# A gated expert layer on one core: a new order for the opening, the chunk loop and the passage to the expert units

## The chip, the cores and the metric

The kernel runs on one core of a Trainium2 chip. The time is the device time of one execution in microseconds (us). Five engines work beside each other: TensorE (PE; its weight loads are listed as PEld), VectorE (DVE), ScalarE (ACT), GpSimd (POOL) and SyncE (SP, which only issues DMAs here). Each takes its instructions in program order and waits on semaphores.

## The reference

`x` is 128 batches x 32 steps x 256. Everything is float32.

```python
q_emb = relu(cond @ W3 + b3)                    # 128 x 256
h = relu(((32 * x + x.sum(1)) * q_emb) @ W2 + b2)   # 4096 tokens x 256
scores = softmax(h @ gate_weight.T)             # 64 adapters
# top 6 of 64 per token; gathered through inv_mapping to 8 experts x 8 adapters;
# scalar = sum per expert; soft = softmax over the 8 of an expert, zeros left out
for f in range(8):                              # expert, w = soft[:, f]
    xe = h + w @ muW[f].T
    gate = silu(fused(xe, gW, gqa, gqb, gs, w)); up = fused(xe, uW, uqa, uqb, us, w)
    y += scalar[:, f] * fused(gate * up, dW, dqa, dqb, ds, w)
# fused(x, W, a, b, s, w) = x @ W.T + s * sum_k w_k (x @ a_k.T) @ b_k.T
out = x + y + (silu(h @ shg.T) * (h @ shu.T)) @ shd.T   # shared expert, inner width 352
```

## The kernel before

Tokens lie along the free axis in 8 chunks of 512 (`NCH` = 8, `CH` = 512), features on the partitions in two halves (`KH` = 2). Products that must be exact to float32 are made from a rounded high part and a low rest (`hs`, `SGs`, `SDs`, `W_even`), three fp32r products for one.

**Opening.** SP and ACT load x of chunk 0, W3, W2 (`w2_in`), the shared weights (`sg_in`, `sd_in`) and the constants. PE makes q_emb, DVE the first x times q (`xq`), PE `h_products(0)`. ACT and POOL split the shared weights into high and low (`boot_hi`, `boot_lo`), DVE turns `inv_mapping` into a 0/1 matrix (`onehot`), then DVE and ACT make chunk 0's h in two halves (L866 to L878).

**Chunks.** `phase1(c)` is written out for c = 0 to 7 on each engine, with the order by hand. For chunk c, PE does `shared_up(c, 0)`, which also holds the router's logits, `groups_to_rows(c - 2)`, `shared_down(c - 1, 1)`, `logits(c)`, `weights_to_rows(c - 1)`, `h_products(c + 2)`, `gather(c - 1)`, `shared_up(c, 1)`, `shared_down(c, 0)`. `shared_up(c + 1, 0)` waits for `shared_mul(c, 1)`, DVE's product of ACT's `shared_silu` with PSUM. DVE also does `h_sums`, `h_total`, `h_low`, `select` (top 6), `weights`, `group_totals` and `groups`; ACT the two activation tables' work (Silu, Exp) and copies; POOL `x_times_q`, the low parts (`shared_low`, L1132), expert 0's `fold(0)`, its `piece` by chunk, and zero fills. `xq` has one buffer, so `x_times_q(c)` waits for `h_products(c - 1)`.

**Passage.** Each engine's loop over `steps` yields first with `prev is None`: chunk 7's routing is finished while unit 0 begins. A unit is an expert and a chunk, 64 in all. SP loads the unit's rows of weights back from scratch memory (`load_unit`, `load_gate_rows`), ACT, DVE and POOL make its activations, PE does `adapters_in`, `gate_up`, `down_adapter`, `down`. `store(c)` on SP writes a chunk's routing rows to scratch; DVE ends its passage on

```python
                    g_adapters(1, 1)
                    dve.wait_ge(soft_out, 64 * NCH)
```

that is, on the landing of all 32 stores. `g_high(1)` and `g_products(1)` prepare expert 1.

**Units.** The other 63 units run in loops of the same body: `adapters_in(next)`, `down_adapter(prev)`, `gate_up(cur)`, `down(prev)` on PE.

Of the kernel before, what the change touches and what calls it, by code (L numbers as in the profile page):

```python
# [69 lines left out]
TINY = 1.0e-30  # L70
GONE = -3.0e38
# [36 lines left out]
def build(nc, xT, condT, W3, vecs, consts, inv, boot, raw_d, scale_d, outT):  # L108
# [3 lines left out]
    with ExitStack() as ctx:  # L112
# [3 lines left out]
        def carve(arena, sizes):  # L116
# [34 lines left out]
        (xq_, W2f, RLs, _, wsel, ex, rep, lg, sS, mS, wTs, top, nm, sm, rs, gs, vs, _, z, st, sTs) = carve(  # L151
            FA, [KH * CH, KH * H, CH, 2 * CH, TT * E, TT * E, TT * E, TT * E, CH, CH, TT * E,
                 *small, 2 * CH - TT * E - sum(small) - TT * E - TT * (E + F), TT * E, TT * (E + F), CH])
        xq = xq_.rearrange("p (k t) -> p k t", k=KH)
        lg, ex, rep, wsel, z, st, top = (v.rearrange("p (j e) -> p j e", j=TT)
                                         for v in (lg, ex, rep, wsel, z, st, top))
        W3s, cTs, invs = sS[:, 0:H], sS[:, H:H + BATCH], z[:, 0, :].bitcast(I32)
        invf, invn = ex[:, 0, :], ex[:, 1, :]
# [27 lines left out]
        def pairs(names):  # L186
            return [[sem(n + "_even"), sem(n + "_odd")] for n in names.split()]

        (q_in, consts_in, x_in, w2_in, sg_in, sd_in, split_in, raw_in, soft_out, y_out) = sems(
            "q_in consts_in x_in w2_in sg_in sd_in split_in raw_in soft_out y_out")  # L190
# [40 lines left out]

        block = ctx.enter_context(nc.Block())
# [3 lines left out]
        def _(sp):  # L236
            sp.dma_start(y[:, :, 0:CH], xT[:, :, 0:CH]).then_inc(x_in, 16)
            sp.dma_start(W3s, W3).then_inc(q_in, 16)
            sp.dma_start(W2f.rearrange("p k m -> p (k m)"), boot[:, BW2:BSG]).then_inc(w2_in, 16)
            sp.dma_start(SGraw.rearrange("p (k m) -> p k m", k=KH),  # L240
# [3 lines left out]
            def load_x(c):  # L244
                sp.wait_ge(x_in, c * 16)
# [28 lines left out]
            sp.wait_ge(boot_hi, 2)  # L274
            sp.wait_ge(boot_lo, 2)
            load_split(0)
            load_rest(0)
            with sp.Fori(3, 6) as c:
                load_x(c)
# [4 lines left out]
            def store(c):  # L284

                sp.wait_ge(sT_cp, c + 1)
                sp.dma_start(soft_d[bass.ds(c * (E + F), E + F), :], sTs[0:E + F, :]).then_inc(soft_out, 16)
                sp.wait_ge(s_hi, c + 1)
                sp.dma_start(packed_d[bass.ds(c * 3 * E, E), :], f32(sfs[0:E, 0, :])).then_inc(soft_out, 16)
                sp.dma_start(packed_d[bass.ds(c * 3 * E + 2 * E, E), :], f32(sfs[0:E, 0, :])).then_inc(soft_out, 16)  # L290
                sp.wait_ge(s_lo, c + 1)
                sp.dma_start(packed_d[bass.ds(c * 3 * E + E, E), :], f32(sfs[0:E, 1, :])).then_inc(soft_out, 16)
# [17 lines left out]
            def load_unit(n, fold=None, more=None):  # L310
# [12 lines left out]
                if fold is not None:  # L323
                    with sp.If(more):
# [6 lines left out]
                             ).then_inc(scl_in[n.p], 16)  # L331
                sp.wait_ge(adp_ok[n.p], n.same)
# [11 lines left out]
            for prev, cur, nxt, (t, _j), more in steps(sp):  # L344
                if prev is None:
# [4 lines left out]
                    load_unit(cur)  # L350
                    load_unit(nxt)
# [26 lines left out]
        def _(pe):  # L378
# [9 lines left out]

            pe.wait_ge(q_in, 16 * 3)
            for m in range(KH):  # L390
                mm = product(PS[:, 2, m * BATCH:(m + 1) * BATCH], [(W3s[:, m * P:(m + 1) * P], cTs)])
            mm.then_inc(q_mm, 1)

            def h_products(c, halves=None):
# [16 lines left out]
            h_products(0, (h0_mm, h_mm))  # L411
            pe.wait_ge(consts_in, 16 * 2)
            pe.wait_ge(onehot_ok, 1)
            pe.wait_ge(boot_hi, 2)
            pe.wait_ge(boot_lo, 2)
# [29 lines left out]
            def logits(c):  # L445

                pe.wait_ge(rl_cp, c + 1)
                pe.wait_ge(lg_ok, c)
                for j in range(TT):
# [11 lines left out]
            def gather(c):  # L461

                pe.wait_ge(wT_cp, c + 1)
                for j in range(TT // 2):
# [24 lines left out]
            def phase1(c):  # L489
                shared_up(c, 0)  # L490
                if c == 0:
                    h_products(1)
# [15 lines left out]
                if c == 0:  # L508
                    h_products(2)
# [784 lines left out]
```

## Time and profile before

| | |
|---|---|
| time, median of 3 runs | 907.06 us (905.22 to 907.11) |
| the profiled execution's own time | 908.17 us |
| its span, first to last instruction | 906.4 us |
| PE busy | 859.0 us, 95% |
| DVE, ACT, POOL busy | 674.0, 576.1, 249.2 us |
| mean granted clock of TensorE | 0.985 |

The profiled execution took 908.17 us, 1.11 us above the median. 1.8 us of it lie outside the span. A granted clock of 1.00 is 2.4 GHz, 0.50 is 1.2 GHz. PE is the busiest engine; what it is not busy, 47 us, lies mostly in the first 60 us and around 155 to 200 us.

### The profile page before, as it was taken

The numbers are of one execution on the slowest core, as the hardware profiler recorded it, in microseconds if no ns is written. First come the engines' busy times: TensorE is split into PE (matmuls) and PEld (weight loads), VectorE is DVE, ScalarE is ACT, GpSimd is POOL, SyncE is SP. The second block draws the span as 40 slices with busy tenths as digits, with TensorE's granted clock in tenths as the row PEclk, the third lists the DMA queues.
The fourth block names the chain that finished last, engine by engine and source line by source line (L and its number), as shares of the span: only waits on it lengthen the run. The fifth ranks groups of instructions, "written<-read, shape, count | busy, mean of one in ns | idle before, by whom it ended". The sixth has DMA issues, their size and how long they took to land.

```text
span 906.4 us, 14201 instructions
## 1 busy us (share of the span) xinstructions
PE 859.0 (95%) x3572; PEld 666.4 (74%) x3572; DVE 674.0 (74%) x1043; ACT 576.1 (64%) x970; POOL 249.2 (27%) x245
## 2 busy tenths in 40 slices
PE   4789998799999999999999999999999999999996
PEld 2456666588868887788788877887788778877884
DVE  3477876577777777777777787777777777777775
ACT  2347676666656666666666666666666666666663
POOL 2255543322232222322232223221322132211110
PEclk9799999899999999999999999999999999999999
DMA  6201114322242223222322232223222322212234
GB/s 223 96 1 42 31 43 140 112 72 71 71 138 79 72 71 121 92 73 73 119 87 74 76 119 86 73 76 122 78 77 75 125 77 74 81 62 73 73 95 152
DMA packets 44533, 79.21 MB, mean 87 GB/s; under 512 B 9120, under 2 KB 10656, under 8 KB 43488
## 3 DMA queue, kind: packets, MB, share of 16 engines
q1 hardware_dynamic: 41344, 68.97, 24.6%
q10 hardware_dynamic: 3168, 10.01, 3.1%
q8 instruction: 8, 0.13, 0.1%
q14 instruction: 13, 0.11, 0.0%
HBM read 70.44 MB, written 8.52 MB: 87 GB/s over the span
## 4 chain that ended last, share of the span: by engine, by line
PE 83%; DVE 5%; issue 3%; DMA 2%; ACT 2%; SPq 2%; POOL 0%; ACTq 0%; DVEq 0%; POOLq 0%
PE ps L382 83%; DMA arena_r<-packed_scratch 1%; ACT arena_f L612 1%; DVE arena_f L829 1%; DMA arena_f<-in_boot 1%; ACT arena_r L612 1%; DMA raw<-in_raw 1%; PE ps L450 1%; DVE arena_f L895 0%; DVE arena_f L885 0%; DVE arena_f L1061 0%; SPq L327 0%; DVE arena_f L929 0%; SPq L264 0%; DVE arena_f L918 0%
## 5 line engine op out<-in xcount | busy, mean ns | idle before, releaser
L612 ACT ACTIVATE arena_r<-arena_f 64x512 fp32r<-64x512 f32 (+2 forms) x472 | 298.1, 632 | 164.8 <-DVE arena_f L1052 67.5
L382 PE MATMUL ps<-h_split,arena_r 128*128 (+1 forms) x960 | 253.0, 402 | 11.1 <-DVE arena_f L885 6.2
L1190 POOL TENSOR_TENSOR arena_f<-arena_f 128x512 f32<-128x512 f32 x64 | 89.4, 1397 | 530.6 <-ACT arena_f L802 530.6
L382 PEld LDWEIGHTS ps<-h_split,arena_r 128*128 128x128 f32 x960 | 180.6, 190 | 60.0 <-issue 11.2
L382 PE MATMUL ps<-h_split,W_even 128*128 (+1 forms) x768 | 201.0, 397 | 0.3
L382 PE MATMUL ps<-arena_r 128*128 128x512 f32 (+1 forms) x736 | 192.3, 398 | 7.6 <-POOL arena_r L1132 3.0
L382 PEld LDWEIGHTS ps<-h_split,W_even 128*128 128x128 f32 x768 | 145.1, 189 | 36.3 <-issue 3.4
L382 PEld LDWEIGHTS ps<-arena_r 128*128 128x128 f32 (+1 forms) x736 | 138.6, 189 | 41.3 <-issue 6.6
L382 PE MATMUL ps<-arena_r,W_even 128*128 128x512 f32 (+1 forms) x640 | 165.9, 396 | 1.3 <-DMA arena_r<-packed_scratch 1.3
L382 PEld LDWEIGHTS ps<-arena_r,W_even 128*128 128x128 f32 (+1 forms) x640 | 120.9, 189 | 29.9 <-issue 1.7
L612 ACT ACTIVATE arena_f<-ps 64x512 f32<-64x512 f32 (+3 forms) x104 | 58.5, 562 | 93.5 <-PE ps L382 86.3
L1055 DVE TENSOR_TENSOR arena_r<-arena_f,arena_r 64x512 fp32r<-64x512 f32 x64 | 50.9, 795 | 45.0 <-ACT arena_r L612 45.0
L1015 DVE TENSOR_TENSOR y<-y,ps 128x1024 f32 (+1 forms) x64 | 77.6, 1213 | 1.9 <-PE ps L382 1.8
L1063 DVE TENSOR_TENSOR arena_r<-arena_f,arena_r 128x512 fp32r<-128x512 f32 x64 | 44.3, 693 | 44.7 <-ACT arena_r L612 44.7
L1037 DVE TENSOR_TENSOR arena_r<-arena_f,arena_r 64x512 fp32r<-64x512 f32 x64 | 43.8, 684 | 44.8 <-ACT arena_r L612 44.8
L1032 DVE TENSOR_TENSOR arena_f<-ps,arena_f 64x512 f32<-64x512 f32 x64 | 43.6, 681 | 12.1 <-ACT arena_f L612 11.0
L1007 DVE TENSOR_TENSOR arena_r<-arena_f,arena_r 64x512 fp32r<-64x512 f32 x64 | 44.5, 695 | 6.1 <-ACT arena_r L612 4.0
L1035 DVE TENSOR_TENSOR arena_f<-arena_f 64x512 f32<-64x512 f32 x64 | 43.7, 683 | 5.5
L1001 DVE TENSOR_TENSOR arena_f<-ps,arena_f 128x512 f32<-128x512 f32 x64 | 43.9, 686 | 5.0 <-issue 2.4
L1052 DVE TENSOR_TENSOR arena_f<-ps,arena_f 64x512 f32<-64x512 f32 x64 | 44.5, 695 | 2.2
L382 PE MATMUL ps<-arena_f 128*128 128x512 f32 (+1 forms) x68 | 35.8, 677 | 10.8 <-DMA arena_f<-in_W 5.8
L1061 DVE TENSOR_TENSOR arena_f<-ps,arena_f 128x512 f32<-128x512 f32 x64 | 44.3, 692 | 2.0
(92 smaller groups left out, 811.5 us busy)
## 6 DMA issues: line engine op xcount, KB each, us to landing
arena_f<-soft_scratch SPq DMA_DIRECT2D x128, 256.0 KB, 3.4
arena_r<-packed_scratch SPq DMA_DIRECT2D x192, 48.0 KB
arena_f<-soft_scratch SPq DMA_DIRECT2D x64, 128.0 KB
raw<-in_raw ACTq DMA_DIRECT2D x6, 1026.0 KB, 4.8
y<-in_xT SPq DMA_DIRECT2D x8, 512.0 KB, 3.9
out_T<-y SPq DMA_DIRECT2D x8, 512.0 KB, 3.8
packed_scratch<-arena_r SPq DMA_DIRECT2D x24, 128.0 KB
scales<-in_scale ACTq DMA_DIRECT2D x6, 384.0 KB, 5.3
```

The source lines that it names most:

```text
L382: mm = pe.matmul(out, lhsT, rhs, start=first and n == 0, stop=last and n == len(parts) - 1)
L612: return act.activation(out, in_, ACT.Copy)
L1001: dve.tensor_tensor(ap, pa, wexp[n.p], ALU.mult).then_inc(ap_ok[n.p], 1)
L1007: dve.tensor_tensor(Vg[n.p][u, :], ap[g, :], f32(Vg[n.p][g, :]), sub).then_inc(vg_lo[n.p], 1)
L1015: dve.tensor_tensor(yc, yc, pY, ALU.add).then_inc(y_add[n.p], 1)
L1035: dve.tensor_tensor(adp[0:KR, :], adp[0:KR, :], wdn[n.p][0:KR, :], ALU.mult).then_inc(adp_ok[n.p], 1)
L1037: dve.tensor_tensor(Rlo[n.p][0:KR, :], adp[0:KR, :], f32(Rhi[n.p][0:KR, :]), sub).then_inc(ad_lo[n.p], 1)
L1052: dve.tensor_tensor(mC[TAILS, :], pC[TAILS, :], sC[TAILS, :], ALU.mult).then_inc(mulC[n.p], 1)
L1055: dve.tensor_tensor(Rlo[n.p][TAILS, :], mC[TAILS, :], f32(Rhi[n.p][TAILS, :]), sub).then_inc(loC[n.p], 1)
L1061: dve.tensor_tensor(mA, pB, sA, ALU.mult).then_inc(mulA[n.p], 1)
L1063: dve.tensor_tensor(Alo[n.p], mA, f32(Ahi[n.p]), sub).then_inc(loA[n.p], 1)
L1190: pool.tensor_tensor(sA, sA, scl[cur.p], ALU.mult).then_inc(scA[cur.p], 1)
```

## The change

- **Loads.** x of chunk 1 is loaded ahead of the shared weights (`x1_in`), chunks 2 and 3 are asked for ahead of SP's wait for the split weights.
- **Zero products.** `keep_warm` runs 10 products of 128x128 zeros on PE as soon as `RLs` is cleared, and 8 after the product for q_emb.
- **Two buffers for x times q**, and h of chunk 1 in banks 2 and 3 of PSUM, so that `h_products(1)` runs before `shared_up(0, 0)`; `h_products(2)` follows it, `h_products(3)` goes ahead of `logits(1)`.
- **Work moved between engines.** The bias of chunk 0's sums and the negated maximum (`nm`) go from DVE to ACT. The shared gate weights are split in two halves. `gather_matrix` (the 0/1 matrix) goes from ahead of chunk 0's h to the end of DVE's chunk 0, and now stands ahead of `h_low(2)`.
- **Chunks.** `groups(c - 1)` goes behind `shared_mul(c, 1)`. In chunks 1 and 6 the gather goes behind `shared_up(c, 1)`, on ACT the exponentials of the groups behind the second Silu. In chunk 7 ACT does the second Silu and its copy ahead of `logits_exp(7)`, and DVE does `shared_mul(7, 1)` and `g_gate_up` ahead of `weights(7)` and `groups(6)`.
- **Passage.** PE begins with `adapters_in(0)`, `shared_down(7, 1)`, `adapters_in(1)`, and does chunk 7's weights, gather and rows later. SP leaves the loads for the down side (`load_down_weights`) behind the gate rows; ACT makes unit 0's wide Silu ahead of `group_rows(7)` and its activations ahead of unit 1's adapters, and issues the last chunk's stores itself at the end (`store_rows(act, 7)`).

```diff
@@ sync
+            sp.dma_start(y[:, :, CH:2 * CH], xT[:, :, CH:2 * CH]).then_inc(x1_in, 16)
...
-            load_x(1)
             load_x(2)
+            load_x(3)
...
-                    load_unit(cur)
-                    load_unit(nxt)
+                    load_unit(cur, down=False)
+                    load_unit(nxt, down=False)
                     store(NCH - 3)
                     next_split(1)
                     next_rest(1)
                     load_gate_rows(cur)
                     load_gate_rows(nxt)
+                    sp.wait_ge(wT_mm, NCH)
+                    load_down_weights(cur)
+                    load_down_weights(nxt)
+                    store(NCH - 2)
                     load_fold(1)
-                    store(NCH - 2)
-                    store(NCH - 1)
@@ tensor
+            def keep_warm(n):
+                for _ in range(n):
+                    product(PS[:, 7, 0:P], [(RLs[:, 0:P], RLs[:, 0:P])])
+            pe.wait_ge(rl_zero, 1)
+            keep_warm(WARM[0])
             pe.wait_ge(q_in, 16 * 3)
...
+            keep_warm(WARM[1])
...
             h_products(0, (h0_mm, h_mm))
+            h_products(1)
...
                 if c == 0:
-                    h_products(1)
+                    h_products(2)
...
+                if c == 1:
+                    h_products(3)
                 logits(c)
...
+                if 2 <= c and c != NCH - 2:
                     gather(c - 1)
                 shared_up(c, 1)
+                if c in (1, NCH - 2):
+                    gather(c - 1)
                 shared_down(c, 0)
...
-                    weights_to_rows(NCH - 1)
                     adapters_in(cur, True)
-                    gather(NCH - 1)
-                    groups_to_rows(NCH - 2)
                     shared_down(NCH - 1, 1)
                     adapters_in(nxt, False)
+                    weights_to_rows(NCH - 1)
+                    groups_to_rows(NCH - 2)
                     gate_up(cur, True, starting=True)
+                    groups_to_rows(NCH - 1)
                     pe.wait_ge(sT_cp, NCH)
                     g_products(1, pG)
@@ scalar
+                act.wait_ge(top_ok, c + 1)
+                act.activation(nm, top[:, :, 0], ACT.Copy, scale=-1.0).then_inc(nm_ok, 1)
...
                 if c == NCH - 1:
                     g_high(0, pA)
+                    shared_silu(c, 1)
+                    shared_high(c, 1)
+                    logits_exp(c)
+                    groups_exp(c - 1)
+                    return
...
                 if prev is None:
-                    routed_rows(NCH - 1)
                     adapters_high(cur)
                     adapters_high_again(cur)
+                    routed_rows(NCH - 1)
                     group_rows(NCH - 2)
                     group_rows_high(NCH - 2)
                     groups_exp(NCH - 1)
                     load_silu()
+                    act.wait_ge(s_mul, NB * NCH)
                     tail_silu(cur)
+                    wide_silu(cur)
                     group_rows(NCH - 1)
+                    activations_high(cur)
+                    adapters_high(nxt)
+                    adapters_high_again(nxt)
                     group_rows_high(NCH - 1)
+                    g_high(1)
+                    store_rows(act, NCH - 1)
+                    continue
@@ vector
                 if c == 0:
-                    shared_mul(0, 0)
                     h_sums(1)
                     h_total(1)
+                    shared_mul(0, 0)
+                    h_low(1)
                     select(0)
-                    h_low(1)
+                    h_sums(2)
                     shared_mul(0, 1)
-                    h_sums(2)
                     h_total(2)
+                    gather_matrix()
                     return
...
+                shared_mul(c, 1)
+                if c in (1, NCH - 2):
+                    group_totals(c - 1)
+                if c == NCH - 1:
+                    g_gate_up(0, 0, pA)
                     weights(c)
                 groups(c - 1)
-                shared_mul(c, 1)
...
                 if prev is None:
-                    dve.wait_ge(wT_mm, NCH)
                     adapters_weighted(cur)
-                    group_totals(NCH - 1)
                     adapters_low(cur)
                     shared_add(NCH - 1)
+                    adapters_weighted(nxt)
+                    group_totals(NCH - 1)
                     groups(NCH - 1)
+                    dve.wait_ge(soft_ok, NCH)
+                    activations(cur)
+                    adapters_low(nxt)
+                    g_adapters(1, 1)
+                    dve.wait_ge(soft_out, 64 * NCH)
+                    continue
@@ gpsimd
+            x_times_q(1)
...
-            x_times_q(1)
+            x_times_q(2)
...
                 if c == 0:
-                    x_times_q(2)
-                    fold(0)
                 if c + 3 < NCH:
                     x_times_q(c + 3)
                 if c == 0:
+                    fold(0)
```

## Rows read from the trace of the kernel before

**Rows 1.** The page, part 1: busy time of TensorE, share of the span, instructions.
```profile
PE 859.0 (95%) x3572; PEld 666.4 (74%) x3572; DVE 674.0 (74%) x1043; ACT 576.1 (64%) x970; POOL 249.2 (27%) x245
```
**Rows 2.** Busy time by stretch: length, each engine's us and instructions, granted clock, DMA.
```profile
0.00:60.00 60.00, 39.01 (x99) 22.69 (x99) 29.55 (x58) 20.30 (x43) 19.69 (x25) 0.83 0.37 121
60.00:155.00 95.00, 85.40 (x365) 59.59 (x364) 73.31 (x183) 67.51 (x145) 44.29 (x42) 1.00 0.18 48
...
300.00:890.00 590.00, 588.32 (x2507) 469.71 (x2506) 457.80 (x645) 389.46 (x626) 144.55 (x140) 1.00 0.28 89
```
**Rows 3.** Timeline of TensorE, opening and first chunks: start, us, instruction, idle before.
```profile
9.21 6.59 PE L382 MATMUL ps<-arena_f 128*128 128x512 f32 x8 [2.16 <-DMA arena_f<-in_boot]
20.25 5.34 PE L382 MATMUL ps<-h_split,arena_r 128*128 128x512 f32 x12 [4.46 <-DVE h_split L877]
25.44 3.60 PE L382 MATMUL ps<-arena_f 128*128 128x512 f32 x8
...
35.06 2.47 PE L382 MATMUL ps<-arena_r 96*128 96x512 f32 x6 [2.79 <-issue]
...
52.49 2.77 PE L382 MATMUL ps<-arena_r 128*128 128x512 f32 x6 [2.99 <-POOL arena_r L1132]
...
65.40 3.04 PE L382 MATMUL ps<-h_split,arena_r 128*128 128x512 f32 x12 [0.95 <-DVE arena_f L885]
...
80.50 3.03 PE L382 MATMUL ps<-h_split,arena_r 128*128 128x512 f32 x12 [0.94 <-DVE arena_f L885]
```
**Rows 4.** Busy time and granted clock in two stretches of the opening.
```profile
8.00:12.00 4.00, 2.79 (x4) 1.26 (x5) 2.30 (x7) 1.58 (x2) 0.47 (x1) 1.00 0.76 289
...
20.00:24.00 4.00, 3.75 (x9) 3.00 (x10) 0.00 (x1) 0.00 (x0) 0.00 (x0) 0.50 0.67 208
```
**Rows 5.** The chain that ended last, in the opening: start, us, what.
```profile
2.16 6.71 DMA arena_f<-in_boot
...
16.56 1.36 DVE arena_f L871
```
**Rows 6.** Timelines of VectorE, ScalarE and GpSimd, 33 to 53 us.
```profile
33.86 4.23 DVE L895 TENSOR_SCALAR arena_f<-arena_f 128x4 f32<-128x4 f32 x1
...
33.64 1.28 ACT L678 ACT_TABLE_LOAD   x1
...
34.92 1.91 POOL L1094 TENSOR_TENSOR arena_f<-y,q_emb 128x1024 f32<-128x1024 f32 x1
36.80 1.26 POOL L1100 TENSOR_TENSOR raw<-raw,scales 128x512 f32<-128x512 f32 x1
38.02 0.72 POOL L1102 TENSOR_TENSOR raw<-raw,scales 64x256 f32<-64x256 f32 x1
46.87 1.92 POOL L1094 TENSOR_TENSOR arena_f<-y,q_emb 128x1024 f32<-128x1024 f32 x1 [8.13 <-PE ps L382]
...
51.08 1.26 POOL L1132 TENSOR_TENSOR arena_r<-arena_f,arena_r 128x512 fp32r<-128x512 f32 x1
```
**Rows 7.** Timelines of VectorE and ScalarE at the end of chunk 2.
```profile
78.34 0.41 DVE L925 SCALAR_TENSOR_TENSOR arena_f<-ps,arena_f 128x256 f32<-128x256 f32 x1
...
79.73 0.63 DVE L885 TENSOR_TENSOR arena_f<-ps,arena_f 128x512 f32<-128x512 f32 x1
...
78.20 0.60 ACT L652 ACTIVATE arena_f<-ps 128x512 f32<-128x512 f32 x1 [0.46 <-PE ps L382]
```
**Rows 8.** Timelines of TensorE in the passage, and of VectorE in a unit.
```profile
153.47 0.44 PE L458 MATMUL ps<-consts,arena_f 128*128 128x128 f32 x2 [1.85 <-DVE arena_f L885]
...
173.75 0.49 PE L382 MATMUL ps<-arena_r,a_packed 120*128 120x512 f32 x1 [3.08 <-DMA arena_r<-packed_scratch]
176.38 0.78 PE L382 MATMUL ps<-tail_hi_lo,down_adapter 112*128 112x512 f32 x1 [2.14 <-DVE arena_r L1063]
...
213.28 0.69 DVE L1001 TENSOR_TENSOR arena_f<-ps,arena_f 128x512 f32<-128x512 f32 x1
...
222.54 0.69 DVE L1063 TENSOR_TENSOR arena_r<-arena_f,arena_r 128x512 fp32r<-128x512 f32 x1 [0.70 <-ACT arena_r L612]
```

More of the change, by code:

```diff
@@ L308, in _, with load_unit @@
                 store(c)
-            def load_unit(n, fold=None, more=None):
+            def load_unit(n, fold=None, more=None, down=True):
                 e = real(n.e)
@@ L331, in load_unit, with load_down_weights @@
                              ).then_inc(scl_in[n.p], 16)
+                if down:
+                    load_down_weights(n)
+            def load_down_weights(n):
+                row = soft_d[bass.ds(n.c * (E + F) + real(n.e) * K, K), :]
                 sp.wait_ge(adp_ok[n.p], n.same)
@@ L392, in _ @@
             mm.then_inc(q_mm, 1)
+            keep_warm(WARM[1])
             def h_products(c, halves=None):
                 pe.wait_ge(xq_ok, c + 1)
-                pe.wait_ge(h_lo, c)
+                pe.wait_ge(h_lo, max(c - 1, 0) if c <= 2 else c)
                 for m in range(KH):
                     ms = slice(m * P, (m + 1) * P)
-                    mm = product(PS[:, m, :], [(W2f[:, k, ms], xq[:, k, :]) for k in range(KH)])
+                    mm = product(PS[:, h_banks(c).start + m, :], [(W2f[:, k, ms], xq[c % 2][:, k, :]) for k in range(KH)])
                     if halves is not None:
@@ L771, in next_expert, with wide_silu, activations_high @@
                 act.dma_start(scb[:, :], bass.AP(row.tensor, row.offset, [[0, P], [1, QW + H]])).then_inc(raw_in, 16)
+            def wide_silu(n):
+                act.wait_ge(gA_mm[n.p], n.now)
+                act.wait_ge(mulA[1 - n.p], n.last)
+                act.activation(sA, pA, ACT.Silu).then_inc(silA[n.p], 1)
+            def activations_high(n):
+                act.wait_ge(mulC[n.p], n.now)
+                act.wait_ge(y_mm[n.p], n.same)
+                copy(Rhi[n.p][TAILS, :], mC[TAILS, :]).then_inc(hiC[n.p], 1)
+                act.wait_ge(ad_mm[1 - n.p], n.last)
+                copy(tail2[0:TAIL, :], mC[OWN, :]).then_inc(thiC[n.p], 1)
+                act.wait_ge(mulA[n.p], n.now)
+                copy(Ahi[n.p], mA).then_inc(hiA[n.p], 1)
+                act.wait_ge(loC[n.p], n.now)
+                copy(tail2[OWN, :], f32(Rlo[n.p][OWN, :])).then_inc(tloC[n.p], 1)
             for prev, cur, nxt, (t, _j), more in steps(act):
                 if prev is None:
-                    routed_rows(NCH - 1)
                     adapters_high(cur)
                     adapters_high_again(cur)
+                    routed_rows(NCH - 1)
                     group_rows(NCH - 2)
@@ L799, in _ @@
                 with when(act, t, (16,), more):
[L800 to L813 removed]
+                    wide_silu(cur)
+                    activations_high(cur)
                 if t in (7, 15):
@@ new lines, in _ @@
+                dve.wait_ge(ad_cp[n.p], n.now)
+                dve.wait_ge(ad_hi[1 - n.p], n.last)
+                dve.wait_ge(ad_lo[1 - n.p], n.last)
+                dve.tensor_tensor(adp[0:KR, :], pad[0:KR, :], adc[0:KR, :], ALU.add).then_inc(ad_sum[n.p], 1)
+                dve.wait_ge(ad_sum[n.p], n.now)
+                dve.wait_ge(wdn_in[n.p], n.same * 16 + 16)
+                dve.tensor_tensor(adp[0:KR, :], adp[0:KR, :], wdn[n.p][0:KR, :], ALU.mult).then_inc(adp_ok[n.p], 1)
+                dve.wait_ge(ad_hi[n.p], n.now)
@@ L1064, in _ @@
+                    activations(cur)
                 if t == 7:
@@ L1173, in _ @@
             shared_low(NCH - 1, 1)
+            group_weights(NCH - 2)
             group_rows_low(NCH - 2)
```

291 lines of the change are left out of this document (147 added, 144 removed).

## The prediction

> **What bounds the kernel now.** I read the page first: TensorE is busy for 859 of 906.4 us [rows 1]. The view by stretches says where the rest is: 21 us idle in the first 60, 10 in the next 95, under 2 in the 590 from 300 on [rows 2]. So the units are held by TensorE's own work, and nothing there is touched. What can be won lies in the opening, once per chunk, and in the passage; how much is decided by which wait follows the one removed. For that I read TensorE's timeline, the chain, and the other engines' timelines around each gap.
>
> **The opening before.** W2 lands at 8.87 [rows 5], `h_products(0)` takes 6.59 us and `shared_up(0, 0)` starts at 20.25, 4.46 us after it ended; idle gaps of 2.79, 2.76 (at 40.29) and 2.99 follow until chunk 1 is through, and `shared_up(2, 0)` starts at 65.40 [rows 3]. Two things besides gaps cost time. The same 8 instructions take 6.59 us at 9.21 and 3.60 at 25.44: the first at half speed although the listed clock is 1.00 there (the list has no earlier record), and the listed clock is 0.50 in 20 to 24 [rows 3, 4]. It came back about 5 us after work resumed at 20.25. And small VectorE instructions wait for GpSimd: L895, 128x4, took 4.23 us and ended where the fold's first multiplication (36.80 + 1.26) ended, past three GpSimd instructions [rows 6].
>
> **The opening after, worked forward.** Zero products start at about 1.4 us (after the clear of `RLs`) and last till the weights for q_emb are there at 5.8. So the clock should be at 2.4 GHz by 9.2, when W2 still sets the start of `h_products(0)`: x of chunk 1 takes the place of the shared weights behind W2, of the same 512 KB. 3.6 us at full clock: end 12.8. `h_products(1)` needs `x_times_q(1)` (x at about 10.4, plus 1.91 [rows 6], 12.3): 12.8 to 16.4. Beside it, chunk 0's sums, bias on ACT, totals, copies and low parts at 0.6 to 0.7 us each end at 16.3; the bias no longer takes the 1.36 us of L871 [rows 5]. The split of the shared weights on POOL (after `x_times_q(1)`: 1.2, 1.2, 1.3) ends at 16.4. `shared_up(0, 0)`: 16.5 to 19.6, 3.7 us earlier and 2.1 shorter, with one `h_products` already done. Then `h_products(2)` to 23.2, `logits(0)`, `shared_up(0, 1)` to 26.6, `shared_down(0, 0)` to 28.2.
>
> Next late is VectorE: the bias sum of `h_sums(2)` has two operands in SBUF and meets `x_times_q(3)`, so `shared_mul(0, 1)` ends at 28.8 and `shared_up(1, 0)` runs 28.9 to 32.0. `shared_down(0, 1)` then waits for POOL: `x_times_q(3)` ends at 28.0, the fold 2.0, the zero fills 2.3 (48.79 to 51.08), `shared_low(0, 1)` 1.26 [rows 6]: 33.6. That is the old 2.99 us wait [rows 3], now 1.6.
>
> `gather_matrix`, six short instructions of 1.4 us in all, now stands at 30.1 on VectorE, under the fold, the fills and `shared_low`, and ahead of `h_low(2)`, for which `h_products(3)` waits (ready else at 35.3). At nothing it is covered by the wait for POOL; if the first is held as long as L895 (4.2) and the rest go in the next gaps, `h_low(2)` ends at 36.6 and `h_products(3)` starts at 36.8; if all are held to the end of POOL's row, 37.6. I take 36.8, by the one row that shows such a train.
>
> The row shows a 128x4 instruction held past three GpSimd instructions [rows 6]. The Trainium skill (SBUF — State Buffer, "Who interferes with whom") says that whichever of the two starts first holds the shared port pair for its whole instruction and the other blocks; by it each of the six waits for one instruction, mostly a fill of 0.5 us, `h_low(2)` is done by 35, and the 1.5 us drop out of the sum.
>
> After `h_products(3)` and `logits(1)` (0.6) the chain to `shared_up(2, 0)` is longer than TensorE's own 5.4 us, since no `h_products` lies in it any more: copy 0.4, top 6 0.65, ACT's three waiting copies, negation 0.2, table load 1.28 [rows 6], exponentials 1.4, table and seed 1.5, Silu 0.6, product 0.7: 7.25 us. 36.8 + 3.6 + 0.6 + 7.25 = 48.2 against 65.40: **17.2 us**. Bounds: 46.7 with the matrix free (18.7); 51.0 with it late and the clock fallen in the gaps of 1.6 and 2.3 us around `shared_down(0, 1)` (14.4).
>
> **The chunks.** Starts of chunks 2 to 6 lie 15.1 us apart with 0.95 idle each, all on `shared_mul` [rows 3]. ACT's Silu ends at 78.80, but DVE does `groups` from 78.34 first and multiplies at 79.73 [rows 7]. With `groups` behind, it multiplies at 78.85 and TensorE goes on without the wait. Then `groups` (1.4) and `group_weights` are late: POOL's `shared_low(c, 1)` ends about 3.3 us into the chunk, where `shared_down(c - 1, 1)` wants it at 3.2, so 0.15 comes back. The negated maximum takes 1.14 us off DVE and puts 0.2 on ACT, behind 0.4 us of slack there. The double `xq` buffer frees POOL, nobody waits for that. I take 0.7 per interval, four intervals: **2.8 us** (1.0 if POOL meets DVE worse, 3.4 if the gap is gone). Chunk 6 to 7: the gather's 0.8 wait goes, and the start of chunk 7 then waits longer for ACT's chain of exponentials and Silu, which loses one 0.3 us exponential and gains the negation: 0.1.
>
> **The passage.** Counted from the start of chunk 7. Removed: 1.85 before 153.47, 1.33 on packed rows, 3.08 on them and 2.14 on unit 0's low part [rows 8], 8.4 us. Chunk 7's wait goes since Silu and `shared_mul(7, 1)` are now ahead of the exponentials; the packed rows since SP has fewer loads and no last stores ahead of them; the low part since unit 0's activations stand ahead of unit 1's.
>
> New waits: `adapters_in(1)` needs unit 0's weighted adapters (one bank, `ap_ok`), which DVE makes after `weights(7)` and `groups(6)`. The exponentials end at +16.3, these two at +18.8, the product at +19.5; TensorE is through `shared_down(7, 1)` at +16.3: 3.3 us. About 1 us more before `g_products(1)` and `down_adapter(0)`, at +33.7 (+37.4 before). Then the stores of chunk 7: ACT comes to them after unit 0's activations, unit 1's four adapter copies, `group_rows_high(7)` and `g_high(1)`, issue ends at +39.3, landing at about +41.5, and only then may DVE leave its passage. Behind that wait are queued unit 2's adapters, unit 0's `adp`, and the activations of unit 1, for which TensorE waits in `down_adapter(1)`. From DVE's first to its last instruction of a unit are 9.95 us (213.28 to 223.23 [rows 8]): +51.3. TensorE would be there at +47.8: 3.5 us. Sum of new waits 7.8, against 8.4 removed. `down_adapter(1)` started at +51.3 before too. A gap like the first has let the clock fall each time (2.79, 2.99, 3.08), and half clock for 4 to 5 us costs about 2; before, the same happened behind the 3.08. I take **1.5 us lost** in all, from 4 lost (clock down twice, chain late) to 5 won (no wait on the stores, clock up).
>
> **Sum.** 17.2 + 2.8 + 0.1 - 1.5 = 18.6 us. Against the profiled execution 908.17 - 18.6 = 889.6; that stood 1.1 above the median of 907.06, so the median comes to 888.5.
>
> **Rivals.**
> - *The passage really pays* (0.20): DVE's exit is not last, because ACT reaches the stores early or unit 1 has more room than I count. Its idle sums then fall by up to 5: gain 21 to 25, 882 to 886. For it: TensorE's four gaps there are all aimed at. Against it: the order of ACT's list.
> - *The opening gives back more* (0.22): the matrix held to the end of POOL's row, and the clock down there: gain 13 to 16, 891 to 894.
> - *The zero products do not raise the clock* (0.04), the change not doing what it says: `h_products(0)` at 6.6 us again, 3.3 lost, 892. The six-us run at 9.21 stayed slow to near its end, which speaks a little for it.
> - *Slower* (0.02): the units enter with DVE or ACT behind and never catch up. DVE's 9.95 us fit in 11.1 with 1.15 to spare; it decides if the period grows by 0.3 us, 63 x 0.3 = 19, from there on it ends at 907 or above. DVE's list in the loop is unchanged, so 1.5 us of its work would have to be added by waits.
>
> The forecast itself (886 to 891) has 0.50; 0.02 is left for no change. The range takes in both neighbours, gain 12 to 25: 882 to 895. A change under 0.2% (1.8 us) is no change here. Faster 0.97, same 0.01, slower 0.02.
>
> **What would show it.** After: `h_products(0)` 3.6 us long at 9.2; `shared_up(0, 0)` at 16.5; chunk 2 at 48; starts of chunks 2 to 6 14.4 apart; TensorE idle 3 us behind `shared_down(7, 1)` and again ahead of unit 1's `down_adapter`, with DVE idle before it until the last store lands; unit period 11.1 as before. Wrong if W2 lands later behind the new load, if gaps over 2 us stay in chunk 1, or if DVE leaves the passage early.

## The result and the profile after

The changed kernel takes 893.54 us in the median of 4 runs (892.81 to 895.37), the kernel before 906.55 in the same comparison: ratio 0.9859, 95% interval 0.9845 to 0.9873. Run again on the chip of the last experiments it came to 0.9848 (0.9828 to 0.9868). So 13 to 15 us are won, where 18.6 were forecast: the direction and the range (882 to 895) hold, the likeliest case's own 886 to 891 does not. 893.5 lies in the band of the second rival (891 to 894). The profiled execution took 893.99 us with a span of 892.2, 14.2 below the span before.

The page of the kernel after, part 1: busy time.

```profile
PE 862.0 (97%) x3608; PEld 670.6 (75%) x3608; DVE 663.1 (74%) x1033; ACT 578.5 (65%) x984; POOL 248.6 (28%) x246
```

The view by stretches answers to [rows 2]: of each stretch the sum of busy time and the instructions of PE, PEld, DVE, ACT and POOL, then granted clock, DMA share and GB/s.

```profile
0.00:60.00 60.00, 50.98 (x185) 34.84 (x186) 38.48 (x81) 32.20 (x67) 26.32 (x31) 0.91 0.39 124
60.00:155.00 95.00, 87.88 (x365) 61.96 (x364) 63.15 (x164) 68.19 (x149) 41.42 (x40) 0.96 0.25 74
```

TensorE's busy time in the first 60 has grown, in part by the zero products (the stretch of 7.40 us in the next view, with the two products for `q_emb` in it). But in the stretch from 60 to 155, where the clock was 1.00 before, it is 0.96 now: that is new, and comes in part from the passage, which now begins in this stretch.

TensorE's timeline, opening and first chunks (start, us, instruction, idle before), answers to [rows 3]:

```profile
1.37 7.40 PE L401 MATMUL ps<-arena_f 128*128 128x128 f32 x40 [1.37 <-POOL arena_f L1173]
9.02 7.11 PE L401 MATMUL ps<-arena_f 128*128 128x512 f32 x16 [0.25 <-issue]
16.57 3.04 PE L401 MATMUL ps<-h_split,arena_r 128*128 128x512 f32 x12 [0.45 <-POOL arena_r L1220]
...
28.46 3.04 PE L401 MATMUL ps<-h_split,arena_r 128*128 128x512 f32 x12 [0.82 <-DVE arena_f L967]
35.25 2.90 PE L401 MATMUL ps<-arena_r 128*128 128x512 f32 x6 [3.74 <-POOL arena_r L1227]
37.94 5.18 PE L401 MATMUL ps<-arena_f 128*128 128x512 f32 x8
...
50.56 4.59 PE L401 MATMUL ps<-h_split,arena_r 128*128 128x512 f32 x12 [2.15 <-DVE arena_f L967]
```

`h_products(0)` and `(1)` run back to back, 7.1 us for 16 instructions; `shared_up(0, 0)` starts at 16.57 (20.25 before), `shared_up(1, 0)` at 28.46 (forecast 28.9). Then the forecast leaves the trace: a gap of 3.74 us, the two stretches behind it at 2.90 and 5.18 instead of 1.6 and 3.6, a gap of 2.15, and `shared_up(2, 0)` itself 4.59 instead of 3.04. It starts at 50.56, 14.8 us earlier than before. The prediction's own sign of being wrong, gaps over 2 us left in chunk 1, is there twice.

The chunks, same view: the starts of chunks 3 to 6 lie 14.24 apart (15.1 before); chunk 7's start has a gap and a slow stretch of its own.

```profile
66.36 3.04 PE L401 MATMUL ps<-h_split,arena_r 128*128 128x512 f32 x12
...
80.59 3.03 PE L401 MATMUL ps<-h_split,arena_r 128*128 128x512 f32 x12
...
122.14 4.59 PE L401 MATMUL ps<-h_split,arena_r 128*128 128x512 f32 x12 [2.36 <-DVE arena_f L967]
```

The passage on TensorE; answers to [rows 8]:

```profile
143.05 2.54 PE L401 MATMUL ps<-h_split,W_even 128*128 128x512 f32 x6 [2.87 <-DVE arena_f L1089]
...
169.46 1.82 PE L401 MATMUL ps<-arena_r,W_even 128*128 128x512 f32 x6 [2.26 <-DVE arena_r L1151]
...
175.86 0.48 PE L401 MATMUL ps<-tail_hi_lo,down_adapter 112*128 112x512 f32 x1 [1.59 <-DVE arena_r L1124]
```

And the instruction with which VectorE leaves it:

```profile
165.93 0.69 DVE L1089 TENSOR_TENSOR arena_f<-ps,arena_f 128x512 f32<-128x512 f32 x1 [3.65 <-DMA packed_scratch<-arena_r]
```

Both new waits are there: 2.87 us for unit 0's weighted adapters, and VectorE idle 3.65 us till the last store lands, behind which TensorE waits 2.26 and 1.59 us. Unit 1's `down_adapter` starts 53.7 us after chunk 7's start (51.3 before). From unit 2 on the units run in 11.1 us as before.

### The profile page after: what moved, and what is told of

The parts are those of the page before. It is cut to its first block, busy times and chain, and to the rows that moved or that the text cites. A ratio compares the mean times of both kernels' runs of the same rounds, so it can differ in the third digit from the quotient of the medians.

```text
span 892.2 us, 14282 instructions
## 1 busy us (share of the span) xinstructions
PE 862.0 (97%) x3608; PEld 670.6 (75%) x3608; DVE 663.1 (74%) x1033; ACT 578.5 (65%) x984; POOL 248.6 (28%) x246
## 4 chain that ended last, share of the span: by engine, by line
PE 82%; DVE 4%; ACT 4%; issue 3%; DMA 3%; SPq 2%; POOL 1%; DVEq 0%; ACTq 0%; POOLq 0%
PE ps L401 81%; DMA raw<-in_raw 1%; DMA arena_r<-packed_scratch 1%; ACT arena_r L649 1%; DMA y<-in_xT 1%; DVE arena_f L967 0%; DMA packed_scratch<-arena_r 0%; ACT arena_f L649 0%; PE ps L481 0%; ACT arena_f L700 0%; SPq L281 0%; ACT L729 0%; ACT arena_f L729 0%; DVE arena_f L1122 0%; DVE arena_f L1149 0%
## 5 line engine op out<-in xcount | busy, mean ns | idle before, releaser
L1116 DVE TENSOR_TENSOR arena_r<-arena_f,arena_r 64x512 fp32r<-64x512 f32 x64 | 49.5, 773 | 44.7 <-ACT arena_r L649 44.7
L1151 DVE TENSOR_TENSOR arena_r<-arena_f,arena_r 64x512 fp32r<-64x512 f32 x64 | 43.7, 683 | 44.7 <-ACT arena_r L649 44.7
L1089 DVE TENSOR_TENSOR arena_f<-ps,arena_f 128x512 f32<-128x512 f32 x64 | 43.8, 685 | 6.7 <-DMA packed_scratch<-arena_r 3.7
L1095 DVE TENSOR_TENSOR arena_r<-arena_f,arena_r 64x512 fp32r<-64x512 f32 x64 | 43.9, 686 | 3.4 <-ACT arena_r L649 1.5
L1108 DVE TENSOR_TENSOR arena_f<-arena_f 48x512 f32<-48x512 f32 x64 | 44.1, 690 | 2.7 <-POOL arena_f L1237 0.7
```

What stands on the lines that cost most here:

```text
L1089: dve.tensor_tensor(ap, pa, wexp[n.p], ALU.mult).then_inc(ap_ok[n.p], 1)
L1095: dve.tensor_tensor(Vg[n.p][u, :], ap[g, :], f32(Vg[n.p][g, :]), sub).then_inc(vg_lo[n.p], 1)
L1108: dve.tensor_tensor(sC[OWN, :], sC[OWN, :], scl[n.p][OWN, :], ALU.mult).then_inc(scC[n.p], 1)
L1116: dve.tensor_tensor(Rlo[n.p][TAILS, :], mC[TAILS, :], f32(Rhi[n.p][TAILS, :]), sub).then_inc(loC[n.p], 1)
```

## The experiments

Each row of time is the ratio of the median to that of the kernel before, run beside it. In the comparison of the result the kernel before took 906.55. The experiments ran on three chips: on the first, with `no_zero_products`, `fills_early`, `matrix_behind` and `groups_alone`, it took 907.98; on the second, with `fold_behind`, `stores_sooner`, `groups6_behind` and `old_passage`, 906.32; on the third, with the other four, 906.92. Across chips the ratios are to be compared, not the times.

| kernel | us | ratio | 95% |
|---|---|---|---|
| changed | 893.54 | 0.9859 | 0.9845 to 0.9873 |
| changed_again (third chip) | 892.01 | 0.9848 | 0.9828 to 0.9868 |
| no_zero_products | 895.89 | 0.9852 | 0.9831 to 0.9872 |
| fills_early | 890.58 | 0.9797 | 0.9780 to 0.9814 |
| matrix_behind | 895.3 | 0.9860 | 0.9843 to 0.9878 |
| groups_alone | 904.07 | 0.9945 | 0.9927 to 0.9963 |
| fold_behind | 890.15 | 0.9815 | 0.9791 to 0.9839 |
| stores_sooner | 890.96 | 0.9828 | 0.9807 to 0.9849 |
| groups6_behind | 892.11 | 0.9840 | 0.9823 to 0.9857 |
| old_passage | 893.71 | 0.9856 | 0.9834 to 0.9877 |
| gaps_filled | 891.44 | 0.9826 | 0.9812 to 0.9839 |
| combined | 881.57 | 0.9724 | 0.9711 to 0.9737 |
| combined_no_opening | 883.29 | 0.9743 | 0.9730 to 0.9757 |

One us is 0.0011. The intervals are 1.2 to 2.2 us to either side, so an edit of 1 us is read from the traces, not from the time.

**What holds chunk 1: GpSimd's row or the 0/1 matrix?** Both in the trace after, VectorE's matrix first:

```profile
29.59 1.32 DVE L952 TENSOR_SCALAR arena_f<-arena_f 128x64 f32<-128x64 f32 x1
30.94 0.69 DVE L954 TENSOR_TENSOR arena_f<-arena_f 128x64 f32<-128x64 f32 x1
31.67 3.48 DVE L956 TENSOR_SCALAR arena_f<-arena_f 128x64 f32<-128x64 f32 x1
35.19 0.54 DVE L959 TENSOR_SCALAR onehot<-arena_f,consts 128x64 f32<-128x64 f32 x2
```

GpSimd in the same time:

```profile
29.57 1.29 POOL L1194 TENSOR_TENSOR raw<-raw,scales 128x512 f32<-128x512 f32 x1 [1.91 <-DMA raw<-in_boot]
...
31.50 0.98 POOL L1257 MEMSET arena_r<- 64x512 f32 x2
32.42 0.98 POOL L1259 MEMSET arena_r<- 96x512 f32 x2
33.36 0.52 POOL L1260 MEMSET tail_hi_lo<- 128x512 f32 x1
33.85 1.25 POOL L1227 TENSOR_TENSOR arena_r<-arena_f,arena_r 128x512 fp32r<-128x512 f32 x1
```

The matrix took 6.4 us from 29.37 to 35.73 instead of 1.4, and `h_low(2)` ended at 36.9 (forecast 36.6). L952 ends with the fold's first multiplication, L954 with the second, L956 only with `shared_low`, past five fills. But GpSimd waited 1.91 us for the fold's rows first, which the forecast had landing in time, so `shared_low(0, 1)` ended at 35.1 and not 33.6, and that is what TensorE waited for.

`fills_early` moves the fills from behind `fold(0)`, where the same lines go, to GpSimd's idle time:

```diff
+            for p in (0, 1):
+                pool.memset(f32(Xu[p][0:KR, :]), 0.0).then_inc(zeros_ok, 1)
+            for p in (0, 1):
+                pool.memset(f32(Xg[p][0:APK.start, :]), 0.0).then_inc(zeros_ok, 1)
+            pool.memset(f32(tail2[:, :]), 0.0).then_inc(zeros_ok, 1)
             x_times_q(1)
```

> The changed kernel with the five zero fills moved from behind fold(0) to GpSimd's idle time in the opening. Theory: GpSimd's row of fold and fills is what shared_down(0, 1) waits for; the 3.74 us gap falls to 1.4, the clock stays up, and the two products behind it take 5.2 instead of 8.1 us: 3 to 5 us gained, 889 to 890. Rival: the 0/1 matrix on VectorE, with h_low(2) behind it, takes the gap over: h_products(3) then waits for h_low(2) and under 1.5 us is gained.

TensorE in that run:

```profile
33.50 1.93 PE L401 MATMUL ps<-arena_r 128*128 128x512 f32 x6 [1.81 <-POOL arena_r L1232]
35.22 5.02 PE L401 MATMUL ps<-arena_f 128*128 128x512 f32 x8
...
47.67 4.57 PE L401 MATMUL ps<-h_split,arena_r 128*128 128x512 f32 x12 [2.14 <-DVE arena_f L967]
```

And VectorE's matrix:

```profile
30.25 1.27 DVE L956 TENSOR_SCALAR arena_f<-arena_f 128x64 f32<-128x64 f32 x1
31.55 2.27 DVE L959 TENSOR_SCALAR onehot<-arena_f,consts 128x64 f32<-128x64 f32 x2
```

The gap is 1.81 us instead of 3.74, although the fold's rows came 0.6 later in this run; chunk 2 starts 2.9 us earlier, and the time falls by 3.0 us by the medians and 5.6 by the ratios: that GpSimd's row holds `shared_down(0, 1)` is borne out. The other half of the expectation is not. The clock fell behind the 1.81 us gap too (the two stretches behind it take 1.93 and 5.02 us, where 5.2 together were expected), and again at chunk 2 (4.57 us for 12 products). The matrix's L956 now ends with the fold's multiplication, and L959's first with `shared_low`.

`matrix_behind` makes the matrix behind `h_low(2)`:

```diff
-                    gather_matrix()
                     return
                 if c < NCH - 1:
                     h_low(c + 1)
+                if c == 1:
+                    gather_matrix()
```

> The changed kernel with the 0/1 matrix made behind h_low(2) and not ahead of it. If GpSimd's row alone sets the gap in chunk 1, h_low(2) 5 us earlier wins nothing: 893 to 894, and the matrix now holds weights(0) instead. If the matrix is the cause: 1 to 3 us gained, 891 to 892.

TensorE's `shared_down(0, 1)`:

```profile
36.80 2.90 PE L401 MATMUL ps<-arena_r 128*128 128x512 f32 x6 [5.30 <-POOL arena_r L1228]
```

`h_low(2)` now ends at 31.8, 5 us earlier, and no time is won: GpSimd's row alone holds chunk 1. In this run the fold's rows landed 1.6 us later than after the change, and the gap grew by just that. The landing is a term of its own: over the traces with this order GpSimd waited 1.91 to 3.51 us for it.

`fold_behind` adds to `fills_early` that the fold goes behind `shared_low(0, 1)`:

```diff
                     shared_low(c - 1, 1)
+                if c == 1:
+                    fold(0)
```

> The changed kernel with the zero fills in the opening, as in fills_early, and fold(0) behind shared_low(0, 1). If GpSimd's row, with its wait for the fold's rows, is all that holds shared_down(0, 1), its gap of 1.81 us goes, the clock stays up through h_products(3) (3.6 and not 5.0 us): 3 to 4 us below fills_early, ratio to the kernel before 0.976. Rival: VectorE's 0/1 matrix and h_low(2) take over and less than 1 us is gained on fills_early: 0.979 to 0.980.

TensorE: `h_products(3)` and chunk 2's start.

```profile
34.50 3.67 PE L401 MATMUL ps<-arena_f 128*128 128x512 f32 x8 [1.53 <-DVE h_split L926]
...
45.60 4.58 PE L401 MATMUL ps<-h_split,arena_r 128*128 128x512 f32 x12 [2.15 <-DVE arena_f L967]
```

The gap before `shared_down(0, 1)` is gone, now `h_products(3)` waits 1.53 us for `h_low(2)` behind the matrix, the clock stays up behind it (3.67 us for 8), and chunk 2 starts at 45.60, 2.1 earlier than in `fills_early` and 5.0 earlier than after the change. So the trace shows what was expected, but the time does not: 0.976 was expected and 0.9815 measured, and against 0.9797 for `fills_early` no gain is shown (another chip, overlapping intervals). The six executions spread from 886.9 us at a mean granted clock of 0.996 to 892.2 at 0.989, so how much work falls on the half clock differs from one execution to the next.

**What are the zero products worth?** `no_zero_products` is `WARM = (0, 0)`.

> The changed kernel without its 18 zero products. If they raised the clock before the first h_products: h_products(0) takes 6.6 us again instead of 3.6, shared_up(0, 0) starts 3 us later, and the time is 2 to 4 us above the changed kernel's 893.5 (896 to 897). Rival: the clock rises in the two products' own 7 us anyway and the wait for the split weights hides the rest: under 1 us.

TensorE: the two `h_products`, `shared_up(0, 0)`, `h_products(3)`, chunk 2's start.

```profile
9.12 9.02 PE L401 MATMUL ps<-arena_f 128*128 128x512 f32 x16 [2.16 <-DMA arena_f<-in_boot]
18.48 3.04 PE L401 MATMUL ps<-h_split,arena_r 128*128 128x512 f32 x12 [0.34 <-POOL arena_r L1220]
...
39.92 3.78 PE L401 MATMUL ps<-arena_f 128*128 128x512 f32 x8
...
51.14 3.05 PE L401 MATMUL ps<-h_split,arena_r 128*128 128x512 f32 x12 [2.15 <-DVE arena_f L967]
```

The 16 instructions take 9.02 us and `shared_up(0, 0)` starts 1.9 later, yet by the ratios the time is the same. The expectation is missed: of the 1.9 us, 1.4 come back where `h_products(3)` takes 3.78 us and not 5.18, because in this execution the clock was back sooner behind the gap. That a gain ahead of such a gap is partly lost again by chance is my reading of one trace; this trace is also of the slowest of the four executions (897.58 us), and what it lost, it lost behind chunk 7's start, which comes only 0.6 us later than after the change.

**The chunks alone.** `groups_alone` is the kernel before with `groups(c - 1)` behind `shared_mul(c, 1)`, nothing else.

> The kernel before with one edit: groups(c - 1) behind shared_mul(c, 1). By the term of the sum: 0.7 to 0.85 us for each of the five starts of chunks 2 to 6, and part of chunk 7's 1.85 us wait: 3.5 to 5 us gained, 902 to 903. Rival: what is saved comes back as a wait for shared_low on GpSimd: under 1.5 us gained.

TensorE: the starts of chunks 2 and 3, and the row of weights ahead of the passage; then GpSimd's `shared_low` in chunk 3.

```profile
61.86 3.05 PE L382 MATMUL ps<-h_split,arena_r 128*128 128x512 f32 x12
...
76.12 3.03 PE L382 MATMUL ps<-h_split,arena_r 128*128 128x512 f32 x12
...
146.51 0.44 PE L458 MATMUL ps<-consts,arena_f 128*128 128x128 f32 x2 [1.83 <-DVE arena_f L885]
```

```profile
78.03 1.30 POOL L1132 TENSOR_TENSOR arena_r<-arena_f,arena_r 128x512 fp32r<-128x512 f32 x1
```

The starts are 14.26 apart with no gap, and 3.9 us are won against the kernel before in the median, 5.0 by the ratio, as expected. (This execution also had a shorter opening, 2.5 us ahead of the one before already in chunk 1, so its spans can't be compared: the same 8 instructions of `h_products(0)` took 5.07 us in it and 6.59 in the other, with the same code up to there.) The wait ahead of the passage stays at 1.83; that part of the expectation is missed. What the forecast took off for GpSimd (0.15 per chunk) is there: its `shared_low` ends 3.21 us into the chunk, and `shared_down` starts at 3.36 against 3.23 before.

**The half clock.** `gaps_filled` puts products of the constant `eye` into TensorE's idle time (`fill_gap(n)` is n products of `eye` with itself into one idle bank); no work of the kernel moves.

```diff
                 shared_down(c, 0)
+                if c in (1, NCH - 2):
+                    pe.wait_ge(lg_ok, c + 1)
+                    fill_gap(10) 
...
                     shared_down(NCH - 1, 1)
+                    pe.wait_ge(lg_ok, NCH)
+                    fill_gap(12)
                     adapters_in(nxt, False)
```

> The changed kernel with products of two 128x128 constants in TensorE's three gaps: 10 ahead of chunks 2 and 7, 12 behind shared_down(7, 1). No work of the kernel moves. If the half clock behind these gaps is part of what the change lost, the two 12-product stretches take 3.04 and not 4.59 us, and the passage's adapters 1.5 and not 2.5: 3 to 5 us gained, ratio 0.981 to 0.983. Rival: the 0.2 us by which the fillers overrun and the waits behind them eat it: under 1 us.

TensorE, chunk 6's end and the passage:

```profile
119.86 2.39 PE L401 MATMUL ps<-consts 128*128 128x128 f32 x20
...
127.08 1.63 PE L401 MATMUL ps<-arena_r 128*128 128x512 f32 x6 [0.86 <-POOL arena_r L1236]
...
139.32 2.84 PE L401 MATMUL ps<-consts 128*128 128x128 f32 x24
142.36 1.66 PE L401 MATMUL ps<-h_split,W_even 128*128 128x512 f32 x6 [0.20 <-DVE arena_f L1098]
```

All stretches of 12 take 3.04 us, the passage's 1.66 (2.54 after the change). On the same chip it is 0.6 us below changed_again in the median and 2.0 by the ratios, less than the 3 to 5 expected: behind the two chunk starts GpSimd's `shared_low` is now late (0.86 here, 1.52 in chunk 2), so 0.6 to 1.3 of each 1.5 us comes back as a wait. The half clock had hidden them. The intervals of the two kernels overlap, so the gain is read from the traces: counted from chunk 7's start, unit 1's `down_adapter` comes at +51.2, with the change at +53.7.

**The passage.** `old_passage` puts chunk 7's order and the passage back as they were; only the loads for the down side stay behind the gate rows.

> The changed kernel with chunk 7's order and the passage as they were before on TensorE, ScalarE, VectorE and GpSimd, and with all stores on SyncE; only the loads for the down side stay behind the gate rows. If the new passage costs 1.5 to 2.5 us, as the two traces side by side say, this one is that much faster than the changed kernel: ratio 0.983 to 0.984. Rival: the passage pays in itself, and the comparison was marred by the clock: 1 to 4 us slower, ratio 0.987 to 0.990.

TensorE: the starts of chunks 2 and 7, unit 0's adapters, unit 0's and unit 1's `down_adapter`.

```profile
49.59 3.03 PE L402 MATMUL ps<-h_split,arena_r 128*128 128x512 f32 x12 [2.14 <-DVE arena_f L974]
...
121.11 4.38 PE L402 MATMUL ps<-h_split,arena_r 128*128 128x512 f32 x12 [2.34 <-DVE arena_f L974]
...
137.20 2.48 PE L402 MATMUL ps<-h_split,W_even 128*128 128x512 f32 x6
...
162.51 0.77 PE L402 MATMUL ps<-tail_hi_lo,down_adapter 112*128 112x512 f32 x1 [2.15 <-DVE arena_r L1182]
...
176.45 0.39 PE L402 MATMUL ps<-tail_hi_lo,down_adapter 112*128 112x512 f32 x1
```

Same time as the changed kernel, both sides of the expectation missed. Counted from chunk 7's start, unit 1's `down_adapter` comes at +55.3 with the old order, +53.7 with the new, +51.3 in the kernel before. So the new order is 1.6 us better than the old one where both start chunk 7 on the half clock, and both lose against the kernel before, which started it at full clock. My reading that the new order costs time in itself falls. Why the old order loses 4 us and not only the 1.3 us of its first stretch can be read in its trace: the clock also fell behind a gap of 1.99 us (2.48 us for the six adapter products, 1.62 in the kernel before) and behind one of 2.18 us at 153.43.

`stores_sooner` and `groups6_behind` take the two waits of the new order one by one.

```diff
+                    group_rows_high(NCH - 1)
                     adapters_high(nxt)
                     adapters_high_again(nxt)
-                    group_rows_high(NCH - 1)
-                    g_high(1)
                     store_rows(act, NCH - 1)
+                    g_high(1)
```

> The changed kernel with group_rows_high(7) ahead of unit 1's adapter copies and g_high(1) behind the stores, so that the last store is issued about 1 us sooner. If VectorE's wait for the last store sets down_adapter(1), VectorE leaves the passage about 1 us sooner and 1 to 1.5 us are gained: ratio 0.984 to 0.985. Rival: another wait (ScalarE's copies for gate_up(1), which come 0.6 us later) eats it: no change.

VectorE's last instruction of the passage:

```profile
163.71 0.69 DVE L1089 TENSOR_TENSOR arena_f<-ps,arena_f 128x512 f32<-128x512 f32 x1 [1.09 <-DMA packed_scratch<-arena_r]
```

TensorE:

```profile
121.92 4.59 PE L401 MATMUL ps<-h_split,arena_r 128*128 128x512 f32 x12 [2.35 <-DVE arena_f L967]
...
162.47 1.24 PE L401 MATMUL ps<-arena_r,W_even 128*128 128x512 f32 x4 [2.10 <-DVE arena_r L1097]
...
173.64 0.49 PE L401 MATMUL ps<-tail_hi_lo,down_adapter 112*128 112x512 f32 x1 [0.26 <-DVE arena_r L1124]
```

Counted from chunk 7's start, VectorE leaves at +41.8 (+43.8 with the change) and unit 1's `down_adapter` comes at +51.7 (+53.7): 2.0 us for 2.0, where 1 to 1.5 were expected, although `gate_up(1)` waits 2.10 for the copies that were moved back. VectorE's exit was what set it. The ratio, 0.9828, agrees, but its interval overlaps with the changed kernel's.

```diff
                     weights(c)
-                groups(c - 1)
+                else:
+                    groups(c - 1)
...
                     adapters_weighted(cur)
+                    groups(NCH - 2)
                     adapters_low(cur)
```

> The changed kernel with groups(6) behind unit 0's weighted adapters on VectorE. The gap behind shared_down(7, 1) falls from 2.87 to 1.5 us; if the clock then stays up too, the chain to the last store moves 2 to 3 us ahead and 2 to 3 us are gained: ratio 0.983. Rival: the gap falls but the clock does too, or the chain over ScalarE does not start from there: under 1 us.

TensorE: unit 0's weighted adapters and unit 1's `down_adapter`.

```profile
140.72 1.66 PE L401 MATMUL ps<-h_split,W_even 128*128 128x512 f32 x6 [1.40 <-DVE arena_f L1090]
...
172.64 0.78 PE L401 MATMUL ps<-tail_hi_lo,down_adapter 112*128 112x512 f32 x1 [2.30 <-DVE arena_r L1125]
```

The gap is 1.40 and the clock stays (1.66 us for what took 2.54); unit 1's `down_adapter` comes at +51.2, 2.5 sooner. Behind its 2.30 us gap the clock falls instead, and by unit 2 only 1.0 is left. The 2 to 3 us expected are missed: the ratio, 0.9840, is 0.7 to 1.7 us better than the changed kernel's two, less than the intervals can show.

**All of it.** `combined` is the fills in the opening, the fold behind `shared_low(0, 1)`, the matrix behind `h_low(2)`, `groups(6)` later, the stores sooner and fillers of 9, 9 and 6; `combined_no_opening` is the same with `WARM = (0, 0)`.

> All that paid: zero fills in the opening, fold(0) behind shared_low(0, 1), the 0/1 matrix behind h_low(2), groups(6) behind unit 0's weighted adapters, the stores sooner, and fillers in the three gaps (9, 9 and 6). If the gains add: 5 from GpSimd's row, 1.5 from h_products(3), 3 from the clock and 2 to 3 in the passage, 11 to 13 us below the changed kernel: ratio 0.971 to 0.974. Rival: the passage's gains overlap (one chain), 8 to 9 us: 0.976.

> The same without the 18 zero products of the opening. With no gap left in chunk 1 that could give it back, their loss should show in full: shared_up(0, 0) 1.9 us later and the time 1.5 to 2.5 us above combined. Rival: no difference, as in the changed kernel.

TensorE in `combined`: the starts of chunks 2 and 7, and unit 1's `down_adapter`.

```profile
44.61 3.05 PE L401 MATMUL ps<-h_split,arena_r 128*128 128x512 f32 x12 [0.47 <-DVE arena_f L976]
...
116.14 3.04 PE L401 MATMUL ps<-h_split,arena_r 128*128 128x512 f32 x12 [0.32 <-DVE arena_f L976]
...
164.23 0.48 PE L401 MATMUL ps<-tail_hi_lo,down_adapter 112*128 112x512 f32 x1 [1.47 <-DVE arena_r L1135]
```

881.57 us, 10.4 below changed_again on the same chip (11 to 13 expected; 11.2 by the ratios) and 25 below the kernel before; the gains add nearly in full. Unit 1's `down_adapter` is at +48.1. Without the opening's zero products it takes 1.7 us more in the median, in ranges that just overlap, and `shared_up(0, 0)` starts 2.2 us later in the trace (18.50 against 16.26): here, where no gap is left in chunk 1 to give it back, they are worth about what the trace shows.

> The changed kernel itself beside the three others on one chip: ratio 0.986 as before.

It gave 0.9848.

## Why the prediction held in direction and fell short in size

**The opening, 17.2 forecast, 14.8 in the trace.** The forward working held to 0.5 us as far as `shared_up(1, 0)`: 16.5 and 16.57, 28.9 and 28.46. The step that failed is "`shared_down(0, 1)` then waits for POOL": the fold's rows were taken as landed at 28.0, they landed at 29.5, and no idle time of GpSimd was in the sum. `matrix_behind`, where a landing 1.6 us later made the gap longer by 1.6, and `fold_behind`, where the gap is gone, show it. Behind the 3.7 us gap the clock fell, which the forecast had only in its lower bound (14.4). Whether it would have stayed up behind the forecast's own 1.6 us is open: behind 1.81 us in `fills_early` it fell, behind 1.53 us in `fold_behind` it did not. The matrix was costed right in its end (36.6 against 36.9), in part by luck: it began 0.7 us sooner than forecast, the long wait fell on its third instruction and not the first, and the row that held it was 1.5 us late. It was off the path: TensorE was through `shared_down(0, 1)` only at 37.9. The 14.8 us are the difference of two single executions, and the kernel before's opening itself can be 2.5 us shorter, as `groups_alone` shows. The Trainium skill (SBUF — State Buffer, "Who interferes with whom") has the pair of ports held for one instruction of whoever comes first; L952 and L954 waited like that, each to the end of the running multiplication, while L956 was passed by six instructions, and `h_low(2)` was done at 36.9 and not by 35. The measurement decides: in a train of GpSimd's instructions the short one may be passed by several.

**The zero products.** They have the clock up in time, as forecast: 7.11 us for 16 instructions is full speed (3.60 for 8, [rows 3]), and in `fold_behind` and changed_again, where the two `h_products` are listed apart, the first took 3.67. Without them the 16 take 9.02 us: they are worth 1.9 us (2.2 in `combined`) and not the 3.3 of the rival's price, which had all of `h_products(0)` at the old 6.6. That price stood on one execution: the same code took 5.07 us in `groups_alone`.

**The chunks, 2.8 forecast, 1.9 in the trace.** The size per interval was right (0.86, forecast 0.7). The first interval is 15.8 us long, since `shared_up(2, 0)` ran on the half clock: the step that took the start of chunk 2 as 7.25 us behind `logits(1)` had a gap of about 2 us in it and did not ask what the clock does behind it. The same for chunk 7, 2.36 us of gap and 1.5 us of slow work; the sum has 0.1 for that interval and nothing for the stretch behind.

**The passage, 1.5 lost forecast, 2.4 in the trace.** Both new waits came as worked out: 2.87 (3.3), and VectorE's exit at +43.8 (+41.5) with unit 1's `down_adapter` at +53.7 (+51.3). The 2.3 us are the half clock, twice (4.59 and 2.54 us for what takes 3.04 and 1.66): in `gaps_filled`, where both stretches kept the full clock, unit 1's `down_adapter` comes at +51.2, where the forecast had it before its allowance for the clock. The term that was too small is that allowance, 1.5 against 2.4. That VectorE's wait for the last store is what decides is shown by `stores_sooner`, 2.0 us for 2.0. That the order costs time in itself, as "1.5 us lost" reads, is wrong by `old_passage`.

In sum 14.8 + 1.9 + 0.2 - 2.4 = 14.5, and 14.2 between the spans. Of the 4.1 us short, 1.1 are the late start of `h_products(3)` (37.9 against 36.8), in which GpSimd's wait for the fold's rows and the half clock of `shared_down(0, 1)` came together; 1.6, 1.5 and 0.9 are half-clock work beyond what the forecast had, in `h_products(3)`, at chunk 2's start and in the passage. About 1 us came back, since the chain to chunk 2 and the chunk intervals are shorter than forecast.

The second rival's band was hit for half its reasons. The matrix was held to the end of GpSimd's row and the clock was down, as it says, but the matrix cost nothing, and the rival puts all its loss, 2.6 to 5.6 us (18.6 less 16 and 13), into the opening, where the trace has 2.4 and the other 1.8 us lie in the chunks and the passage. That the range held to within 1.5 us of its end is owed to its width more than to the working.

## What to carry to other kernels

When TensorE is the bound, price a gap twice: its length, and the work behind it at half clock. In this kernel a gap of 2.1 us ahead of chunk 2 was followed by 1.5 us of loss in seven of nine traces, and products on constants in the gap gave it back, as far as the next engine was not late itself. When work is moved under another engine's row, add what that row waits for, its DMAs too; and when the last wait of a passage is a store's landing, move the store's issue, not the wait.

## What the runs showed of the hardware

- The clock can fall behind a gap of about 2 us, and does not always. Nine traces have 2.13 to 2.15 us of idle time ahead of chunk 2: in seven the 12 products took 4.46 to 4.59 us instead of 3.04, in `old_passage` and `no_zero_products` 3.03 and 3.05. Behind the 2.33 to 2.36 us ahead of chunk 7 they were slow in all nine (4.36 to 4.59). 1.81 us in `fills_early` was followed by slow work, 1.85 us in the kernel before [rows 8] was not, and none of the gaps of 1.0 to 1.76 us in the traces was. The Trainium skill (TensorE: Matmul & The Clock Gate, "HAM oscillation — how this bites in real kernels") says that a TensorE that waits between bursts falls back to half rate and pays the ramp each time. The fall is as this trace shows it, 4.59 us against 3.04 with the gap filled in `gaps_filled`; that it comes each time is not borne out by the two traces with 3.03 and 3.05.
- Products on zeros and on a constant keep the clock up like any others: with `eye` in the gaps the mean granted clock of the traced execution of `combined` is 1.000 (0.988 after the change, 0.985 before).
- A VectorE instruction on SBUF alone, 128x64 and 0.2 us long, took 3.48 us while GpSimd ran five zero fills and a subtraction one behind the other; 4.17 and 4.19 us in `no_zero_products` and `matrix_behind`, with one more multiplication ahead of them.
